# Moving the third layer's feed-forward weight quantisation into the second layer's feed-forward

**Profiler page.** One profiled execution on the slowest core, in us unless ns is written; L12 is line 12 of the kernel. 1 busy time (PEld: TensorE's weight loads), 2 busy tenths in 40 slices (PEclk: granted clock), 3 DMA queues, 4 the chain that ended last, 5 costly groups with the idle time before them and its releaser, 6 DMA issues. The chain is left out here.

```text
span 1009.8 us, 14790 instructions
## 1 busy us (share of the span) xinstructions
PE 768.1 (76%) x5228; PEld 460.3 (46%) x5228; DVE 577.3 (57%) x1424; ACT 445.1 (44%) x671; POOL 366.2 (36%) x742
## 2 busy tenths in 40 slices
PE   4799776798668779999978888755779977457660
PEld 2545363534332255776842222342444544357660
DVE  6888336601582174111278886488688837627663
ACT  3277613320247733223133778414237744137751
POOL 5477336100464531000051221210347733267572
PEclk9699979999768999999975999965769999757875
DMA  8330000000014001111011300000014000437622
GB/s 293 106 107 21 2 0 1 1 1 0 1 53 127 11 0 53 34 30 42 10 32 53 104 1 2 1 0 1 16 49 126 2 2 1 136 83 162 189 87 75
DMA packets 33630, 50.83 MB, mean 50 GB/s; under 512 B 4181, under 2 KB 22869, under 8 KB 33305
## 3 DMA queue, kind: packets, MB, share of 16 engines
q1 hardware_dynamic: 31576, 45.87, 14.7%
q0 software_dynamic: 1984, 4.07, 2.2%
HBM read 37.41 MB, written 12.52 MB: 49 GB/s over the span
## 5 line engine op out<-in xcount | busy, mean ns | idle before, releaser
L744 ACT ACTIVATE l_attn_probs<-psum 128x1024 f32<-128x1024 f32 (+3 forms) x256 | 190.0, 789 | 67.2 <-PE psum L685 66.7
L845 DVE TENSOR_REDUCE l_attn_maxes<-psum 128x1 f32<-128x512 f32 (+2 forms) x320 | 183.3, 629 | 36.2 <-PE psum L665 21.6
L702 PE MATMUL psum<-l_attn_probs,l_attn_v_now 128*32 128x512 f32 (+3 forms) x1024 | 110.5, 505 | 13.6 <-POOL l_attn_probs L566 10.2
L661 PE MATMUL psum<-heads_kT,heads_qT 64*128 64x512 bf16 (+3 forms) x384 | 103.9, 358 | 19.4 <-DVE l_attn_maxes L845 13.7
L138 POOL TENSOR_TENSOR rstd<-var_eps,minus_half 128x4 f32<-128x4 f32 x24 | 24.7, 1028 | 252.6 <-DVE var_eps L124 252.6
L566 POOL TENSOR_SCALAR_AFFINE_SELECT l_attn_probs<-l_attn_probs 128x256 f32<-128x256 f32 x192 | 79.7, 424 | 82.1 <-ACT l_attn_probs L744 79.9
L145 PE MATMUL psum<-constants 128*128 128x256 f32 x184 | 59.2, 487 | 32.5 <-PEq L1560 11.6
L685 PE MATMUL psum<-l_attn_q2T,heads_kT 64*128 64x512 bf16 (+3 forms) x384 | 68.9, 347 | 8.5 <-ACT l_attn_q2T L798 4.2
L1748 DVE SCALAR_TENSOR_TENSOR l_ffn_acc<-psum,l_ffn_gates,l_ffn_acc 128x128 f32<-128x128 f32 x64 | 18.0, 344 | 91.6 <-PE psum L1731 91.6
L163 ACT COPY x_normed_T<-psum 128x512 f32<-128x512 f32 x24 | 14.0, 586 | 115.9 <-PE psum L153 115.9
L145 PEld LDWEIGHTS psum<-constants 128*128 128x128 f32 x184 | 44.5, 250 | 42.6 <-issue 34.4
(11 more groups left out here) (341 smaller groups left out, 1458.8 us busy)
## 6 DMA issues: line engine op xcount, KB each, us to landing
l_ffn_w_up<-in_l_up SPq DMA_DIRECT2D x31, 256.0 KB
l_attn_stacks<-l_attn_split SPq DMA_DIRECT2D x24, 192.0 KB, 2.9
heads_qT<-l_attn_stacks SPq DMA_DIRECT2D x24, 192.0 KB
heads_kT<-l_attn_stacks SPq DMA_DIRECT2D x24, 192.0 KB
l_ffn_w<-in_l_w SPq DMA_DIRECT2D x16, 256.0 KB, 2.9
l_ffn_w_down<-in_l_down SPq DMA_DIRECT2D x31, 129.0 KB, 3.0
l_attn_stacks<-l_attn_split SPq DMA_DIRECT2D x24, 128.0 KB, 2.6
constants<-in_consts SPq DMA_DIRECT2D x1, 1686.0 KB, 6.9
```

Of the source, the lines that this page charges most:

```text
L661: last = pe.matmul(out, heads_of(qT, g, h // 2, half)[:, qt * P:(qt + 1) * P], heads_of(kT, g, h // 2, half)[:, 0:width], start=True, stop ...
L702: last = pe.matmul(core.bank[6][32 * h:32 * h + 32, q_from:SEQ], v_now[g % 2][:, kt, h, :], probs[(g * TPB + kt) % 3][:, h, q_from:SEQ], s ...
L744: act.activation(probs[(g * TPB + kt) % 3][:, 2 * pair:2 * pair + 2, q_from:SEQ], core.psum[:, b0:b0 + 2, 0:SEQ - q_from], ACT.Square if S ...
L845: dve.tensor_reduce(maxes[g % 2][:, qt, heads[0]:heads[-1] + 1:2], ring_bank(item)[:, 0:len(heads) * width].rearrange("p (h w) -> p h w", ...
```

**Old kernel.**

| quantity | value |
|---|---|
| time, median of 3 (lowest to highest) | 1016.44 us (1016.09 to 1016.63) |
| the profiled execution: its time, its span | 1011.49 us, 1009.8 us |
| mean granted clock of TensorE in the span | 0.862 |
| busy: PE, PEld | 768.1 us (76%), 460.3 us (46%) |
| busy: DVE, ACT, POOL | 577.3 us (57%), 445.1 us (44%), 366.2 us (36%) |

**Task.**

```python
def _weight_quant(w):
    scale = 1.0 / jnp.clip(jnp.mean(jnp.abs(w)), 1e-05)
    wq = jnp.clip(jnp.round(w * scale), -1.0, 1.0) / scale
    return w + jax.lax.stop_gradient(wq - w)
def _act_quant(x):
    scale = 127.0 / jnp.clip(jnp.max(jnp.abs(x), axis=-1, keepdims=True), 1e-05)
    xq = jnp.clip(jnp.round(x * scale), -128.0, 127.0) / scale
    return x + jax.lax.stop_gradient(xq - x)
def _bitlinear(x, w):
    return jnp.einsum('bsi,oi->bso', _act_quant(x), _weight_quant(w))
# L2 feed-forward: down(silu(gate(x)) * up(x)), each of the three a _bitlinear, inner size 512
...
x = x + _L1_ffn_ref(_layernorm(x, axis=-1), L1_ffn_router_w, L1_ffn_router_b, L1_ffn_w1, L1_ffn_w2)
x = x + _L2_attn_ref(_layernorm(x, axis=-1), L2_attn_mask, L2_attn_Wq, L2_attn_Wk, L2_attn_Wv, L2_attn_Wout)
x = x + _L2_xattn_ref(_layernorm(x, axis=-1), ctx_768, L2_xattn_Wq, L2_xattn_Wk, L2_xattn_Wv, L2_xattn_Wo, L2_xattn_bo)
x = x + _L2_ffn_ref(_layernorm(x, axis=-1), L2_ffn_w_gate, L2_ffn_w_up, L2_ffn_w_down)
```

**Patch.** The tile of quantised weights and the three means now belong to the core and are allocated before the second layer's feed-forward; they are released after the third layer's. In `gated_experts`, DVE runs the sum of absolute weights and the rounding after its gates and its initial accumulator and before the first expert's accumulation, and PE runs the matmul that sums over partitions between the second expert's up projection and the first expert's down projection. In `quantised_feed_forward`, the same instructions are gone from DVE and PE. Lines that only pass names along are cut.

```diff
 ...
+    sums_in, sums_ps, wq_ready = sig("ff_sums"), sig("ff_sums_ps"), sig("ff_wq")
 ...
+        sizes, w_scale, rounded = sbuf("sizes", [P, 3]), sbuf("w_scale", [P, 3]), sbuf("rounded", [P, 3, 512])
+        w3 = later_w[:, :].rearrange("p (k c) -> p k c", k=3)
+
+        def sum_weights(dve):
+
+            dve.wait_ge(later_sem, 16)
+            dve.tensor_reduce(sizes[:, :], w3, AXIS.X, ALU.add, apply_absolute_value=True).then_inc(sums_in.handle, 1)
+
+        def quantise_weights(dve, link):
+
+            dve.wait_ge(sums_ps.handle, sums_ps.at(1))
+            link(dve.tensor_scalar(core.weight_means[:, :], core.bank[0][:, 0:3], 1.0 / (P * 512), 1e-5, ALU.mult, ALU.max))
+            link(dve.reciprocal(w_scale[:, :], core.weight_means[:, :]))
+            for k in range(3):
+                link(dve.tensor_scalar(rounded[:, k, :], w3[:, k, :], w_scale[:, k:k + 1], MAGIC, ALU.mult, ALU.add))
+                link(dve.tensor_scalar(rounded[:, k, :], rounded[:, k, :], -MAGIC, 1.0, ALU.add, ALU.min))
+                dve.tensor_scalar(core.wq[:, k, :], rounded[:, k, :], -1.0, None, ALU.max).then_inc(wq_ready.handle, 1)
 
 ...
                 pe.wait_ge(exp_in.handle, exp_in.at(1))
                 up(pe, 0, 0, 0, first=True)
                 up(pe, 1, 1, 0)
+                pe.wait_ge(sums_in.handle, sums_in.at(1))
+                pe.matmul(core.bank[0][:, 0:3], core.ones[:, :], sizes[:, :], start=True, stop=True)\
+                  .then_inc(sums_ps.handle, 1)
                 down(pe, 0, 0, 0, first=True)
                 with pe.Fori(1, E // 2) as i:
                     up(pe, i * 2, 0, i)
 ...
                 link(dve.tensor_tensor(acc[:, :, :], core.xn[:, :, :], spread(gates[:, :, E], 2, D), ALU.mult))
+                sum_weights(dve)
+                quantise_weights(dve, link)
                 with dve.Fori(0, E // 2) as i:
                     for p in range(2):
                         accumulate(dve, i * 2 + p)
 ...
-def quantised_feed_forward(core, w, w_sem):
+def quantised_feed_forward(core):
 ...
-        sizes = sbuf("sizes", [P, 3])
-        means = sbuf("means", [P, 3])
-        w_scale = sbuf("w_scale", [P, 3])
-        rounded = sbuf("rounded", [P, 3, 512])
-        wq = sbuf("wq", [P, 3, 512], BF16)
 ...
                 norm_tensor(core, pe)
-                pe.wait_ge(sums_in.handle, sums_in.at(1))
-                pe.matmul(core.bank[2][:, 0:3], core.ones[:, :], sizes[:, :], start=True, stop=True)\
-                  .then_inc(sums_ps.handle, 1)
                 for t in range(TILES):
                     pe.wait_ge(xq_ready.handle, xq_ready.at(t + 1))
                     if t == 0:
 ...
                     last = pe.transpose(out[:, (t % TPB) * P:(t % TPB + 1) * P], xq[:, t, :], core.ident_bf)
                     if t % TPB == TPB - 1:
                         last.then_inc(xT_ps.handle, 1)
-                pe.wait_ge(wq_ready.handle, wq_ready.at(3))
                 for t in range(TILES):
                     pe.wait_ge(xT_ready.handle, xT_ready.at(t // TPB + 1))
                     if t >= 2:
 ...
                 link = Chain(dve, chain)
-                dve.wait_ge(w_sem, 16)
-                w3 = w[:, :].rearrange("p (k c) -> p k c", k=3)
-                dve.tensor_reduce(sizes[:, :], w3, AXIS.X, ALU.add, apply_absolute_value=True)\
-                   .then_inc(sums_in.handle, 1)
                 norm_vector(core, dve)
-                dve.wait_ge(sums_ps.handle, sums_ps.at(1))
-                link(dve.tensor_scalar(means[:, :], core.bank[2][:, 0:3], 1.0 / (P * 512), 1e-5, ALU.mult, ALU.max))
-                link(dve.reciprocal(w_scale[:, :], means[:, :]))
-                for k in range(3):
-                    link(dve.tensor_scalar(rounded[:, k, :], w3[:, k, :], w_scale[:, k:k + 1], MAGIC, ALU.mult, ALU.add))
-                    link(dve.tensor_scalar(rounded[:, k, :], rounded[:, k, :], -MAGIC, 1.0, ALU.add, ALU.min))
-                    dve.tensor_scalar(wq[:, k, :], rounded[:, k, :], -1.0, None, ALU.max).then_inc(wq_ready.handle, 1)
                 xn_done = core.sig("ln_xn")
                 dve.wait_ge(xn_done.handle, xn_done.at(TILES))
 ...
+    quantised = core.ctx.enter_context(ExitStack())
+    core.wq = quantised.enter_context(core.nc.sbuf_tensor("l2_ffn_wq", [P, 3, 512], BF16))
+    core.weight_means = quantised.enter_context(core.nc.sbuf_tensor("l2_ffn_means", [P, 3], F32))
+    gated_experts(core, w["l1_ffn"], w_sem["l1_ffn"], streamed["l1_w1"], streamed["l1_w2"],
+                  w["l2_ffn"], w_sem["l2_ffn"])
     attend(2)
     attend_context(2)
-    quantised_feed_forward(core, w["l2_ffn"], w_sem["l2_ffn"])
+    quantised_feed_forward(core)
+    quantised.close()
     attend(3)
     core.turned.close()
     attend_context(3)
```

More of the change, by code:

```diff
@@ L1674, with gated_experts @@
 L1F = {"router": slice(0, 9), "bias": slice(9, 18)}
-def gated_experts(core, w, w_sem, w1_dram, w2_dram):
+def gated_experts(core, w, w_sem, w1_dram, w2_dram, later_w, later_sem):
     nc, sig = core.nc, core.sig
+    sums_in, sums_ps, wq_ready = sig("ff_sums"), sig("ff_sums_ps"), sig("ff_wq")
     E, N, C = L1_EXPERTS, L1_EXPERTS + 1, L1_INNER // P
@@ L1820, in gated_experts @@
     norm_close(core)
-    for s, total in ((logits_ps, 1), (exp_in, 1), (exp_out, 1), (w1_in[0], 16 * E // 2), (w1_in[1], 16 * E // 2),
+    for s, total in ((logits_ps, 1), (exp_in, 1), (exp_out, 1), (sums_in, 1), (sums_ps, 1), (wq_ready, 3), (w1_in[0], 16 * E // 2), (w1_in[1], 16 * E // 2),
                      (w2_in[0], 16 * E // 2), (w2_in[1], 16 * E // 2), (up_ps, E * C), (h_ready, E * C),
@@ L1829 @@
 L2F = {"gate": slice(0, 512), "up": slice(512, 1024), "down": slice(1024, 1536)}
-def quantised_feed_forward(core, w, w_sem):
+def quantised_feed_forward(core):
     nc, sig = core.nc, core.sig
     C = L2_INNER // P
-    sums_in, sums_ps, wq_ready, xq_ready = sig("ff_sums"), sig("ff_sums_ps"), sig("ff_wq"), sig("ff_xq")
+    wq, means, xq_ready = core.wq, core.weight_means, sig("ff_xq")
     xT_ps, xT_ready, gu_ps, gate_ready, gu_read = (sig("ff_xT_ps"), sig("ff_xT"), sig("ff_gu_ps"),
@@ L2003, in quantised_feed_forward @@
     norm_close(core)
-    for s, total in ((sums_in, 1), (x_gate_ready, 1), (sums_ps, 1), (wq_ready, 3), (xq_ready, TILES), (xT_ps, BATCH), (xT_ready, BATCH),
+    for s, total in ((x_gate_ready, 1), (xq_ready, TILES), (xT_ps, BATCH), (xT_ready, BATCH),
                      (gu_ps, TILES), (gate_ready, TILES), (gu_read, TILES), (hq_ready, TILES), (hT_ps, TILES),
@@ L2674, in run_layers @@
     attend_context(1)
-    gated_experts(core, w["l1_ffn"], w_sem["l1_ffn"], streamed["l1_w1"], streamed["l1_w2"])
+    quantised = core.ctx.enter_context(ExitStack())
[3 more added lines that the diff above has]
+                  w["l2_ffn"], w_sem["l2_ffn"])
     attend(2)
     attend_context(2)
-    quantised_feed_forward(core, w["l2_ffn"], w_sem["l2_ffn"])
+    quantised_feed_forward(core)
+    quantised.close()
     attend(3)
```

**Predicted.** The prediction took DVE alone to set the pace where the third feed-forward opens. From 1016.44 us it took 6.57 for the removed work and added 0.05 (semaphore) and 0.3 (new matmul): 1010.2 us, range 1008.6 to 1011.9.

**Effect.** The edit saved 0.54% of the run time.

| | before | after |
|---|---|---|
| time, median | 1015.78 us (1011.37 to 1016.63, 6 runs) | 1009.24 us (1005.82 to 1011.54, 6 runs) |
| ratio, 95% interval | | 0.9946 (0.9922 to 0.9969) |
| the profiled execution: its time, its span | 1011.49 us, 1009.8 us | 1009.46 us, 1007.7 us |
| mean granted clock of TensorE | 0.862 | 0.861 |

The kernel became faster by 0.54%, which is 5.5 us with an interval from 3.1 to 7.9 us; the two medians lie 6.5 us apart. Single runs of one kernel lie some 5 us apart, so the whole time says little about terms of a few tenths. The traces, taken stage by stage, say more.

A forecast was written before the change was run, and what follows sets the result against it.

The forecast's parts named there:

- The step that the sum ahead of the norm (1.67 us) and the work between the norm and the reduction of the activations (4.90 us) stand in series: Opening of the third feed-forward, DVE: removing both saves 6.57 us, less 0.05 for the last normed tile's semaphore.
- The step that the norm's transposes on PE are not on the path: Third feed-forward, PE: nothing downstream but the reuse of two PSUM banks asks for these transposes; no time counted.
- The step that DVE's work hides in the second feed-forward and only the new matmul costs, 0.3 us: Second feed-forward: first accumulation starts about 1 us later, unfelt by PE; the new matmul in PE's stream adds 0.3 us.
- The limit that the prediction named: Second feed-forward: PE's next down projection writes the accumulation's PSUM bank again only after its up projections end, at 419.55 us.
- The rival that the clock takes it all back: Next attention's opening: TensorE's clock at 0.5 adds about 7 us, giving 1017.2 us; chance 0.02 for slower by over 0.2%.

**Why the prediction was right.**

The forecast was 1010.2 us, 0.6% faster; the kernel took 1009.24 us, ratio 0.9946 with an interval of 0.9922 to 0.9969. That the total came within 1 us is in part luck: single runs of one kernel lie 5 us apart, and five further runs of the changed kernel had a median of 1006.16 us, outside the forecast range of 1008.6 to 1011.9, beside 1013.58 us for the kernel before. What bears the forecast out is the length of the two touched stages.

**The main cause.** The sum of the absolute weights and their rounding stood in series on DVE, on the path that sets the end of the third feed-forward, and now stand in the second feed-forward, where DVE waits for PE. The third feed-forward shrank from 50.61 and 50.63 us in two traces of the kernel before to 43.81 and 44.12 us in two of the changed one, and it took 44.12 and 43.62 us in two more kernels that have it unchanged (those that repeat the rounding in the second feed-forward). With the rounding alone put back into it, it took 47.96 us, 3.84 more than 44.12. With one more sum ahead of its norm it took 45.78 us, 1.66 more. Together these are 5.50 us of the 6.51 us between 50.63 and 44.12; the other 1.0 is the two operations that make the means and scales and the 0.54 us wait for PE's sum over partitions, which the traces show gone but which no run took back alone.

**The step that the sum ahead of the norm (1.67 us) and the work between the norm and the reduction of the activations (4.90 us) stand in series, 6.57 us less 0.05.** Held: 6.51 us between the second traces of the two kernels, 6.80 between the first. The 0.3 us beyond goes with TensorE's clock, which the prediction had left to its range. The two traces of the changed kernel show it, in the stretches around the transposes of the activations (length, busy time by engine, granted clock, DMA share, GB/s). The first trace:

```profile
677.20:679.20 2.00, 0.40 (x4) 0.23 (x4) 1.85 (x8) 0.58 (x1) 0.00 (x0) 1.00 0.00 0
679.20:681.40 2.20, 2.01 (x8) 0.64 (x8) 0.34 (x3) 1.41 (x2) 0.00 (x0) 0.61 0.00 0
```

and the second trace, where the same transposes and matmuls start 1.6 us earlier:

```profile
675.00:677.60 2.60, 0.40 (x4) 0.23 (x4) 2.34 (x9) 0.58 (x1) 0.00 (x0) 1.00 0.00 0
677.60:680.00 2.40, 2.31 (x8) 0.86 (x8) 0.31 (x3) 1.34 (x2) 0.00 (x0) 0.50 0.00 0
```

In the first, the last four transposes still ran at the upper level (0.40 us); in the second, the clock had already fallen and they took 0.61. In both traces of the kernel before it had fallen ahead of all eight, which start at 679.62 and at 683.21 us and take 0.61 us by four. The stretches ahead of them (same columns), in the first trace and in the second:

```profile
675.00:679.00 4.00, 0.00 (x0) 0.00 (x0) 3.79 (x12) 0.00 (x0) 0.00 (x0) 0.50 0.00 0
```

```profile
679.00:682.00 3.00, 0.00 (x0) 0.00 (x0) 2.86 (x10) 0.00 (x0) 0.00 (x0) 0.50 0.00 0
```

PE idled 8.27 us ahead of these transposes in the kernel before, and 3.06 and 3.40 us in the two traces of the changed one. So with the shorter idle time the clock stays up for some of the work in some executions: the stage took 43.62 to 44.12 us in four traces, 0.5 us apart.

**The step that the norm's transposes on PE are not on the path.** Held. In the changed kernel they end at 674.49 us, after DVE's norm at 673.63, and yet the extra sum ahead of the norm lengthened the stage by its full 1.66 us.

**The step that DVE's work hides in the second feed-forward and only the new matmul costs, 0.3 us.** Held, with the size a little high. In two traces that reach that stage 0.02 us apart, the second feed-forward took 125.15 us before and 125.37 with the added work, so 0.22 us. In the pair whose first 32 up matmuls both took 16.76 us it is 126.34 and 126.55. Of the 0.22 us, 0.14 is the matmul itself and 0.08 the slower down matmuls behind it. The first accumulation began at 410.04 instead of 409.26 us, where about 410.1 was forecast, and PE did not feel it. The limit that the prediction named, PE's next write to the PSUM bank that the accumulation reads, is the real one: with the rounding done three times PE touched it (95.03 us to the next norm instead of 94.62), and with five times it waited 8.81 us.

**The rival that the clock takes it all back, with the opening of the next attention at the lower level, 1017.2 us.** This did not happen. In the first trace of the kernel before, the granted clock was 0.95 in the 8 us from 717 us on. The same 8 us of that opening, from 2.07 us behind its norm's start on (same columns as above), first in the changed kernel's first trace and then in the second trace of the kernel before:

```profile
714.64:722.64 8.00, 7.67 (x28) 5.37 (x28) 3.13 (x15) 3.52 (x11) 4.04 (x9) 0.84 0.00 1
```

```profile
720.60:728.60 8.00, 7.67 (x28) 5.30 (x28) 3.02 (x15) 3.42 (x11) 4.03 (x9) 0.82 0.00 1
```

The clock there was partly lower in the changed kernel, but no lower than the kernel before shows by itself. Behind the changed stage the kernel took 294.87 and 294.67 us before, 295.13 and 293.16 after. What varies blurs the comparison: 381.55 to 386.24 us passed up to the second feed-forward in eight traces, though no instruction there differs. For part of that it goes with the clock: the stage that starts near 261 us took 97.56 to 97.71 us in the four traces with a mean granted clock of 0.92 or 0.93 in it, and 98.34 to 98.65 us in the four with 0.86. The first pair of traces had drawn 381.99 and 386.24, which is the main reason why their spans differ by only 2.1 us although the changed stage alone gave 6.8.

**What stays open.** The sum from the stages is 6.3 us (6.51 less 0.22), a ratio of 0.9938. The first interval holds it; that of the repeated changed kernel, 0.9877 to 0.9935, just misses it. No stage was found for a larger gain. The other kernels fit their stages: with the extra sum, 6.3 less 1.66 us makes a ratio of 0.9954, and 0.9954 was measured; with the rounding back, 6.3 less 3.84 makes 0.9976, and 0.9962 (0.9940 to 0.9983) was measured; with the rounding three times over, 6.3 less 0.41 makes 0.9942, and 0.9940 was measured. So chance in those five runs is the likelier reading, but that was not shown.

**What to carry to other kernels.**

Work that depends only on weights can be moved to where its engine waits for another. Check two things there: what it inserts into the engine that is busy (here one small matmul, 0.22 us), and which buffer that busy engine takes up next, since the hidden time ends there (here 8.4 us beyond what was used: the delayed first reads of the bank end at 415.49 + 1.12 = 416.61 us, and PE writes it again at 425.04). Judge such a change by the length of the touched stages in several traces, not by the difference of two spans: here two spans differed by 2.1 us and the stage by 6.8.

**What the runs showed of the hardware that was not expected.**

An overrun of hidden time cost more than its own length where it stopped TensorE. With the rounding five times over, in one run, 8.81 us of waiting brought 2.67 us more, as the granted clock was 0.50 just behind the wait and 64 matmuls took 10.08 us instead of 7.41.

The same instructions also meet the rise of the clock at different points from execution to execution. The first 32 up matmuls of the second feed-forward took 15.64 to 15.70 us in four traces and 16.60 to 16.76 in the other four, with and without the change. In the first traces of the two kernels the mean granted clock over them was 0.89 (before) and 0.83 (changed). The Trainium skill, page "TensorE: Matmul & The Clock Gate", Part 1, says that the chip's watch over TensorE's activity runs freely and does not start with the kernel, so that the same kernel warms up at different points from run to run. The traces agree with that: these matmuls differ by 1 us between executions of the same code.
